# GpSimd operations in pieces of 128x512, mean and distance on ScalarE, and drain queues in another order, in a gated attention kernel with a mixture of experts

## The chip, the core and the metric

The kernel runs on one core of a Trainium2 chip, as one program in which each engine has its own list of instructions: TensorE (PE; its weight loads PEld), VectorE (DVE), ScalarE (ACT), GpSimd (POOL) and SyncE (SP), which here only issues transfers. The lists are kept in step by semaphores alone. The metric is the device time of one execution in microseconds (us), less being better.

## What is computed

`x` and `ctx` are 8 sequences of 256x512, float32. Two stages follow each other.

```python
x = x + tanh(g_xattn) * xattn(layernorm(x), ctx)
x = x + tanh(g_ffn) * ffn(layernorm(x))
# xattn, per sequence: theta, phi, g are 256 -> 128 projections
p   = softmax(theta(ctx).T @ phi(x))              # 512 x 512
t   = g(x) @ p.T                                  # 128 x 512
h   = relu((t - mean(t)) * rsqrt(var(t) + eps) * gamma + beta)   # over all of t
out = out_w @ h + out_b + ctx
# ffn: 8 experts, 2048 tokens of 512 features
w   = golden_weights(sigmoid(x @ Wr / temperature))   # a zone, else the best two
out = sum over e of w[e] * ((silu(x @ Wg[e]) * (x @ Wu[e])) @ Wd[e])
```

## The kernel before

**Attention, in turns.** `turns` calls each engine's `turn(i, has)` for i = -1 to 7. In turn i TensorE starts sequence i (`theta_and_phi`, `score`, `values`) and carries on older ones: `transpose_prob`, `attend` and `mean` for i-1, `variance` and `attention_out` for i-2, `transpose_x` for i-3, `router` for i-5. The mean and variance of `t` run over partitions too: VectorE takes mean and variance of each partition (`statistics_h`, into `mvh`), TensorE multiplies the means by a 128x128 matrix of 1/128 (`mean`, into a column of PSUM), VectorE's `mean_and_spread_h` (L1076) copies the result to `muh` (L1078), subtracts (`dh`, L1080) and adds the squared distance to the partition's variance (`vh`, L1082), and in the next turn TensorE averages `vh` (`variance`, L1430). `z_first` (L1061) and `z_second` normalise, ScalarE's `hid_of` applies the ReLU. `inverse_deviation_h` and `inverse_deviation_2` raise to the power -1/2 on GpSimd, and `normalised_2` (ScalarE) and `transpose_x` prepare the second stage's input.

**Split numbers and block forms.** The experts' products are done in float16 with a high and a low part of each operand (three matmuls per product), and each 2x2-block product is formed from seven products instead of eight. So ScalarE casts the high parts (`x_high`, `x_high_sums`, `w_high_blocks`, `w_high_sums`, `w_high_down`, `hidden_high`) and GpSimd subtracts them for the low parts: `x_low` (L451, up to 128x1024 at once), `w_low_blocks` (L479, 128x1024), `w_low_sums` (L488, 128x2048), `w_low_down` (L494, 128x2048) and `h_low` (L501, 128x512). `x_sums` and `w_sums` form block sums.

**Weights.** 24 matrices, three per expert, pass through one buffer `raw`: SP's `load_raw(n)` waits for `raw_free`, VectorE's `weights_maximum(n)` finds each partition's largest magnitude, TensorE's `spread_maximum(n)` (L1510) brings it to all partitions, VectorE's `weights_scale(n)` (L901) reads it (L904) and derives a power of two in small dependent operations, `raw` is scaled (`w_in_place`: on VectorE for n below 3, L918, on ScalarE after that), split, and freed by GpSimd. `router_weights_scale` (L883) does the same for the router's 512x8 matrix.

**Drain and units.** After the turns each engine has a `drain()`: an order written out by hand in which the end of the attention, the routing and the first two units are interleaved (L567, L784, L1158, L1562). A unit q is half of the rows of one expert for 1024 tokens: `products1` to `products7` on TensorE, `first_products` and `gate..` (Silu) on ScalarE, `sum_..` and `hidden..` on VectorE, low parts on GpSimd. Units 2 to 31 then run in a loop, with the `down` products of the group before among them, which VectorE's `combine` adds to `acc`. Expert weights come from `route_z_of`, `route_distances`, `route_zone`, `route_top`, `route_fallback` and `route_mix`: chains of VectorE operations of 128x64 and less, with Exp on ScalarE between (`route_inhibition`, `route_weights`). Engines run their lists strictly in order, so whatever stands behind a wait waits too.

Of the kernel before, what the change touches and what calls it, by code (L numbers as in the profile page):

```python
# [13 lines left out]
P = 128  # L14
# [19 lines left out]
def build(nc, x, ctx_in, g_xattn, g_ffn, theta_w, theta_b, phi_w, phi_b, g_w, g_b, ln_gamma, ln_beta,  # L34
# [30 lines left out]
    with ExitStack() as stack:  # L65
# [114 lines left out]
        dh = sb("dh", [P, 1])  # L180
        vh = sb("vh", [P, 1])
# [64 lines left out]
        mu_read = sem("mu_read")  # L246
        vh_ready = sem("vh_ready")
# [178 lines left out]
        def _(pool):  # L426
# [24 lines left out]
            def x_low(b):  # L451
                tok = slice(b * P, (b + 1) * P)
                pool.wait_ge(xh_ready, b * 2 + 2)
                nc.gpsimd.tensor_tensor(xl[:, X11, :, tok], xt[:, 0, :, 0, :], xh[:, X11, :, tok], ALU.subtract)
                nc.gpsimd.tensor_tensor(xl[:, X21:X22 + 1, :, tok], xt[:, 1].rearrange("p k j t -> p j k t"),
                                        xh[:, X21:X22 + 1, :, tok], ALU.subtract)
                pool.wait_ge(xhs_ready, b + 1)
                nc.gpsimd.tensor_tensor(xl[:, XT1:XT4 + 1, :, tok], xsum, xh[:, XT1:XT4 + 1, :, tok], ALU.subtract) \
                    .then_inc(xl_ready, 1)
# [19 lines left out]
            def w_low_blocks(n):  # L479
                e, w = n // 3, n % 3  # L480
                h, l = wfh[e % 2][w], wfl[e % 2][w]
                pool.wait_ge(wh_blocks, e * 5 + w * 2 + 1)
                nc.gpsimd.tensor_tensor(l[:, W11:W12 + 1].rearrange("p s k n -> p (s k) n"), raw[:, :, 0:256],
                                        h[:, W11:W12 + 1].rearrange("p s k n -> p (s k) n"), ALU.subtract)
                pool.wait_ge(wh_blocks, e * 5 + w * 2 + 2)
                nc.gpsimd.tensor_tensor(l[:, W22], raw[:, 2:4, 256:512], h[:, W22], ALU.subtract).then_inc(raw_free, 1)

            def w_low_sums(n):  # L488
                e, w = n // 3, n % 3
                pool.wait_ge(wh_sums, e * 2 + w + 1)  # L490
                nc.gpsimd.tensor_tensor(wfl[e % 2][w][:, WS1:WS4 + 1], sums_view(e % 2, w),  # L491
                                        wfh[e % 2][w][:, WS1:WS4 + 1], ALU.subtract).then_inc(wl_ready, 1)

            def w_low_down(n):  # L494
                e = n // 3
                pool.wait_ge(wh_blocks, e * 5 + 5)
                nc.gpsimd.tensor_tensor(wdl[e % 2], raw[:], wdh[e % 2], ALU.subtract).then_inc(wl_ready, 1)
                pool.wait_ge(wl_ready, n + 1)
                pool.sem_inc(raw_free, 1)
# [67 lines left out]
            def drain():  # L567
                inverse_deviation_h(6)
                x_sums(4)
                x_low(4)  # L570
                w_low_down(2)
                inverse_deviation_h(7)
                x_low(5)
                inverse_deviation_2(6)
                low11(0)
                inverse_deviation_2(7)
                x_low(6)
                low22(0)
                low21(0)
                x_low(7)  # L580
                low12(0)
                low11(1)
                low22(1)
                low21(1)
                low12(1)
# [17 lines left out]
        def _(act):  # L603
# [125 lines left out]

            def turn(i, has):  # L730
# [27 lines left out]
                if i == 2:  # L758
                    act.wait_ge(wr_scaled, 1)
                    nc.scalar.activation(wrh, wr_raw[:], ACT.Copy, scale=scale[:, NW:NW + 1]).then_inc(wrh_ready, 1)  # L760
# [6 lines left out]
                if has(0):  # L767
# [5 lines left out]
                    for j in range(TT):  # L773
                        nc.scalar.activation(prob[:, j], prob[:, j], ACT.Copy, scale=rinv[:, j:j + 1]) \
                            .then_inc(prob_ready, 1)
                if i == 2:
# [3 lines left out]
                if has(3):  # L780
                    x_copied(i - 3)
                    x_high(i - 3)

            def drain():  # L784
# [7 lines left out]
                w_high_down(2)  # L792
                route_inhibition(0)
                x_copied(5)
                x_high(5)
                route_weights(0)
                x_high_sums(5)
                gate11(0)
                hid_of(9)
                high11(0)  # L800
                normalised_2(9)
# [10 lines left out]
                gate12(0)  # L812
                x_high_sums(7)
                first_products(1)
                high12(0)
                gate11(1)
# [46 lines left out]
        def _(dve):  # L863
# [19 lines left out]
            def router_weights_scale():  # L883
                dve.wait_ge(wr_spread, 1)
                dve.wait_ge(am_spread, 1)
                nc.vector.tensor_reduce(am_all[:, NW:NW + 1], ps_max_router, AX.X, ALU.max).then_inc(wr_scaling, 1)
                dve.wait_ge(wr_scaling, 1)
# [12 lines left out]

            def weights_scale(n):  # L901
                e, w = n // 3, n % 3
                dve.wait_ge(am_spread, n + 1)
                nc.vector.tensor_reduce(am_all[:, n:n + 1], ps_max(n), AX.X, ALU.max).then_inc(w_scaling, 1)  # L904
# [156 lines left out]
            def z_first(i):  # L1061
                since(dve, hid_ready, i - 2)
                nc.vector.scalar_tensor_tensor(z, tx, muh[:], gamma, ALU.subtract, ALU.mult).then_inc(z1_done, 1)
# [11 lines left out]

            def mean_and_spread_h(i):  # L1076
                dve.wait_ge(mu_mm, i)
                nc.vector.tensor_copy(muh[:], ps_mu).then_inc(mu_read, 1)  # L1078
                dve.wait_ge(mu_read, i * 2 - 1)
                nc.vector.tensor_tensor(dh[:], mvh[:, 0:1], muh[:], ALU.subtract).then_inc(mu_read, 1)  # L1080
                dve.wait_ge(mu_read, i * 2)
                nc.vector.scalar_tensor_tensor(vh[:], dh[:], dh[:], mvh[:, 1:2], ALU.mult, ALU.add).then_inc(vh_ready, 1)  # L1082
# [20 lines left out]
            def turn(i, has):  # L1103
# [33 lines left out]
                if i in (1, 4, 7):  # L1137
                    weights_maximum((i - 1) // 3)
                if has(1):
# [5 lines left out]
                if has(1):  # L1145
                    mean_and_spread_h(i)
# [3 lines left out]
                if i == 1:  # L1150
                    router_weights_scale()
                if i in (1, 4, 7):
                    weights_scale((i - 1) // 3)
                    w_in_place((i - 1) // 3)
                if i == 2:
                    router_weights_low()

            def drain():  # L1158
# [40 lines left out]
                route_top(M2)  # L1199
# [88 lines left out]
            for q in range(2, UNITS):  # L1288
# [5 lines left out]
                if n is not None:  # L1294
                    weights_scale(n)
# [8 lines left out]
                if q == 3:  # L1304
                    route_top(M1)
# [20 lines left out]
        def _(pe):  # L1326
# [297 lines left out]
            for q in range(2, UNITS):  # L1624
# [40 lines left out]
```

## Time and profile before

| | us |
|---|---|
| median of 3 runs (lowest, highest) | 1126.55 (1123.64, 1129.78) |
| the profiled execution: its time | 1127.85 |
| the profiled execution: its span, first to last instruction | 1125.9 |
| TensorE busy in the span | 1077.6 |
| VectorE, GpSimd, ScalarE busy | 671.9, 478.7, 426.2 |

The times are of whole executions, the span is what the trace shows; 1.95 us lie around it. "Busy" of TensorE holds pipelined matmuls whose ends are modelled, so a busy TensorE is not one at its peak. PEclk is the clock granted to TensorE, 1.00 being 2.4 GHz. In the views an arrow out<-in names the tiles written and read, "<-" after a time names what ended a wait, and L with a number is a line of the kernel.

### The profile page before, as it was taken

The numbers are of one execution on the slowest core, as the hardware profiler recorded it, in microseconds if no ns is written. First come the engines' busy times: TensorE is split into PE (matmuls) and PEld (weight loads), VectorE is DVE, ScalarE is ACT, GpSimd is POOL, SyncE is SP. The second block draws the span as 40 slices with busy tenths as digits, with TensorE's granted clock in tenths as the row PEclk, the third lists the DMA queues.
The fourth block names the chain that finished last, engine by engine and source line by source line (L and its number), as shares of the span: only waits on it lengthen the run. The fifth ranks groups of instructions, "written<-read, shape, count | busy, mean of one in ns | idle before, by whom it ended". The sixth has DMA issues, their size and how long they took to land.

```text
span 1125.9 us, 13496 instructions
## 1 busy us (share of the span) xinstructions
PE 1077.6 (96%) x5018; PEld 510.5 (45%) x5018; DVE 671.9 (60%) x1132; ACT 426.2 (38%) x620; POOL 478.7 (43%) x364
## 2 busy tenths in 40 slices
PE   7998877879999999999999999999999999999998
PEld 3554543434444444444444444444444444444443
DVE  4988877867845554555455555555555555554442
ACT  4675764444223432333223332433134313432220
POOL 3478885445332553155315531553155315531110
PEclk9999998989999999999999999999999999999999
DMA  6131101001110111011101110111011101100112
GB/s 206 38 113 38 57 1 38 1 1 38 38 38 1 38 38 38 1 38 38 39 1 38 38 38 1 38 38 38 1 38 38 38 1 38 38 1 1 38 38 75
DMA packets 22064, 39.67 MB, mean 35 GB/s; under 512 B 2672, under 2 KB 3312, under 8 KB 22000
## 3 DMA queue, kind: packets, MB, share of 16 engines
q1 hardware_dynamic: 20864, 38.29, 10.2%
q8 instruction: 40, 0.66, 0.2%
q10 hardware_dynamic: 1136, 0.53, 0.2%
q14 instruction: 24, 0.20, 0.1%
HBM read 34.62 MB, written 4.19 MB: 34 GB/s over the span
## 4 chain that ended last, share of the span: by engine, by line
PE 85%; DVE 9%; issue 3%; POOL 2%; DMA 1%; ACT 1%; SPq 0%; DVEq 0%; POOLq 0%; ACTq 0%
PE bank L1345 16%; PE bank L1348 16%; PE bank L1347 16%; PE bank L1413 10%; PE bank L1414 10%; PE bank L1415 10%; PE bank L1461 2%; PE bank L1472 1%; DVE tiles L976 1%; PE bank L1479 1%; PE bank L1427 1%; DMA out_bc<-in_L_xattn_out_b_dram 1%; PE bank L1450 1%; DVE acc L1089 1%; PE bank L1508 0%
## 5 line engine op out<-in xcount | busy, mean ns | idle before, releaser
L1345 PE MATMUL bank<-xh,wset 128*128 128x512 f16 x896 | 342.1, 382 | 5.6 <-ACT tiles L663 2.9
L1347 PE MATMUL bank<-xl,wset 128*128 128x512 f16 x896 | 341.9, 382 | 0.0
L1348 PE MATMUL bank<-xh,wset 128*128 128x512 f16 x896 | 341.9, 382 | 0.0
L505 POOL TENSOR_TENSOR slot_l<-tiles,slot_h 128x512 f16<-128x512 f32 x128 | 148.1, 1157 | 448.0 <-ACT slot_h L676 447.9
L676 ACT CAST slot_h<-tiles 128x512 f16<-128x512 f32 x128 | 79.1, 618 | 399.9 <-PE bank L1415 170.1
L1413 PE MATMUL bank<-wset,slot_h 128*128 128x512 f16 x512 | 194.8, 381 | 3.8 <-POOL slot_l L505 3.8
L1414 PE MATMUL bank<-wset,slot_h 128*128 128x512 f16 x512 | 194.8, 380 | 0.0
L1415 PE MATMUL bank<-wset,slot_l 128*128 128x512 f16 x512 | 194.6, 380 | 0.0
L1283 DVE SCALAR_TENSOR_TENSOR acc<-bank,coef,acc 128x512 f32<-128x512 f32 x128 | 95.8, 750 | 162.3 <-PE bank L1415 161.3
L981 DVE TENSOR_TENSOR tiles<-bank,tiles 128x512 f32<-128x512 f32 x160 | 110.4, 690 | 83.7 <-PE bank L1348 47.5
L984 DVE SCALAR_TENSOR_TENSOR tiles<-bank,h_scale,tiles 128x512 f32<-128x512 f32 x160 | 119.6, 748 | 60.7 <-PE bank L1348 60.7
L1345 PEld LDWEIGHTS bank<-xh,wset 128*128 128x128 f16 x896 | 88.4, 99 | 110.6 <-ACT tiles L663 3.4
L1348 PEld LDWEIGHTS bank<-xh,wset 128*128 128x128 f16 x896 | 88.1, 98 | 107.3 <-issue 2.7
L1347 PEld LDWEIGHTS bank<-xl,wset 128*128 128x128 f16 x896 | 88.2, 98 | 103.5 <-issue 2.2
L671 ACT ACTIVATE tiles<-tiles,unscale 128x512 f32<-128x512 f32 x96 | 69.0, 719 | 52.4 <-DVE tiles L981 52.4
L1413 PEld LDWEIGHTS bank<-wset,slot_h 128*128 128x128 f16 x512 | 50.3, 98 | 65.5 <-issue 5.8
L1415 PEld LDWEIGHTS bank<-wset,slot_l 128*128 128x128 f16 x512 | 50.2, 98 | 60.9 <-issue 0.8
L1414 PEld LDWEIGHTS bank<-wset,slot_h 128*128 128x128 f16 x512 | 50.3, 98 | 60.7 <-issue 0.8
L491 POOL TENSOR_TENSOR wset<-wset 128x2048 f16<-128x2048 f32 x16 | 65.3, 4084 | 0.0
L999 DVE SCALAR_TENSOR_TENSOR tiles<-bank,h_scale,tiles 128x512 f32<-128x512 f32 x32 | 24.0, 751 | 58.5 <-PE bank L1348 42.3
L639 ACT ACTIVATE raw<-raw,scale 128x2048 f32<-128x2048 f32 x21 | 42.0, 2002 | 42.5 <-DVE scale L875 42.5
L1016 DVE TENSOR_TENSOR tiles<-tiles 128x512 f32<-128x512 f32 x32 | 34.7, 1083 | 38.0 <-ACT tiles L671 37.9
(165 smaller groups left out, 1141.5 us busy)
## 6 DMA issues: line engine op xcount, KB each, us to landing
raw<-in_L_ffn_Wg_dram SPq DMA_DIRECT2D x8, 1024.0 KB, 5.2
raw<-in_L_ffn_Wu_dram SPq DMA_DIRECT2D x8, 1024.0 KB, 5.2
raw<-in_L_ffn_Wd_dram SPq DMA_DIRECT2D x8, 1024.0 KB, 5.2
acc<-in_x_dram SPq DMA_DIRECT2D x8, 512.0 KB, 4.8
out_dram<-acc SPq DMA_DIRECT2D x16, 256.0 KB, 2.0
tiles<-in_ctx_dram SPq DMA_DIRECT2D x7, 512.0 KB, 3.7
tiles<-in_ctx_dram ACTq DMA_DIRECT2D x1, 512.0 KB, 4.2
wset<-in_L_xattn_ln_gamma_dram SPq DMA_DIRECT2D x1, 256.0 KB, 3.9
```

The costliest lines, as they stand in the source:

```text
L505: nc.gpsimd.tensor_tensor(slot_l[:, o], of, slot_h[:, o], ALU.subtract).then_inc(hl_ready, 1)
L671: nc.scalar.activation(tile, tile, ACT.Silu, scale=unscale[:, 3 * e:3 * e + 1]).then_inc(done, 1)
L676: nc.scalar.copy(slot_h[:, slot(s, a, i, b)], of).then_inc(hh_ready, 1)
L981: nc.vector.tensor_tensor(of, ps, used, ALU.add).then_inc(done, 1)
L984: nc.vector.scalar_tensor_tensor(of, ps, h_scale[:, q // 4:q // 4 + 1], used, ALU.mult, ALU.add) \
L1283: nc.vector.scalar_tensor_tensor(acc[:, n], ps_down[t % 4][:], coef[:, e, n:n + 1], acc[:, n], ALU.mult, ALU.add).then_inc(combined, 1)
L1345: nc.tensor.matmul(ps[:], a, xh[:, form_x, k, tok], start=(fresh and k == 0), stop=False, skip_group_check=True)
L1347: nc.tensor.matmul(ps[:], a, xl[:, form_x, k, tok], start=False, stop=False, skip_group_check=True)
L1348: last = nc.tensor.matmul(ps[:], b, xh[:, form_x, k, tok], start=False, stop=(k == 1), skip_group_check=True)
L1413: nc.tensor.matmul(ps_down[t % 4][:], a, wdh[e % 2][:, f, :], start=(n == 0), stop=False)
L1414: nc.tensor.matmul(ps_down[t % 4][:], a, wdl[e % 2][:, f, :], start=False, stop=False)
L1415: last = nc.tensor.matmul(ps_down[t % 4][:], b, wdh[e % 2][:, f, :], start=False, stop=(n == 3))
```

## The change

GpSimd's `x_low`, `w_low_blocks`, `w_low_sums` and `w_low_down` work in pieces of 128x512, only the last piece raising the semaphore. `mean_and_spread_h` is taken out: ScalarE's new `mean_of` squares the distance straight from PSUM into `dh2` and copies the mean to `muh`, and TensorE's `variance` adds two products, of the partitions' variances and of `dh2`. The scaling of the router's weights and of the first three matrices is split: the reading of PSUM stays in its turn, the scaling moves to the next turn, or into the drain. The lists of the drain and of units 2, 3 and 31 get another order.

```diff
@@ x_low, POOL
+                for n in range(0, 4, 2):
+                    last = nc.gpsimd.tensor_tensor(xl[:, XT1 + n:XT1 + n + 2, :, tok], xsum[:, n:n + 2],
+                                                   xh[:, XT1 + n:XT1 + n + 2, :, tok], ALU.subtract)
+                last.then_inc(xl_ready, 1)
@@ w_low_blocks, POOL
+                for k in range(2):
+                    nc.gpsimd.tensor_tensor(l[:, W11 + k], raw[:, 2 * k:2 * k + 2, 0:256], h[:, W11 + k], ALU.subtract)
@@ w_low_sums, POOL
+                for n in range(4):
+                    last = nc.gpsimd.tensor_tensor(wfl[e % 2][w][:, WS1 + n], sums_view(e % 2, w)[:, n],
+                                                   wfh[e % 2][w][:, WS1 + n], ALU.subtract)
+                last.then_inc(wl_ready, 1)
@@ w_low_down, POOL
+                for k in range(KF):
+                    last = nc.gpsimd.tensor_tensor(wdl[e % 2][:, k], raw[:, k], wdh[e % 2][:, k], ALU.subtract)
+                last.then_inc(wl_ready, 1)
@@ drain, POOL
                 x_low(4)
-                w_low_down(2)
                 inverse_deviation_h(7)
+                inverse_deviation_2(6)
                 x_low(5)
-                inverse_deviation_2(6)
...
                 low12(0)
+                w_low_down(2)
@@ mean_of and turn, ACT
+            def mean_of(i):
+                act.wait_ge(mu_mm, i)
+                since(act, var_mm, i - 1)
+                nc.scalar.activation(dh2[:], ps_mu, ACT.Square, bias=mvh[:, 0:1], scale=-1.0)
+                since(act, z1_done, i - 1)
+                nc.scalar.copy(muh[:], ps_mu).then_inc(mu_ready, 1)
...
-                if i == 2:
+                if i == 3:
                     act.wait_ge(wr_scaled, 1)
...
+                if has(1):
+                    mean_of(i)
+                if has(3):
+                    x_copied(i - 3)
+                    x_high(i - 3)
                 if i == 2:
                     w_high_blocks(0)
                 if i == 5:
                     w_high_blocks(1)
-                if has(3):
-                    x_copied(i - 3)
-                    x_high(i - 3)
@@ drain, ACT
                 tx_of(8)
-                w_high_down(2)
+                x_copied(5)
+                mean_of(8)
+                x_high(5)
                 route_inhibition(0)
-                x_copied(5)
-                x_high(5)
                 route_weights(0)
-                x_high_sums(5)
                 gate11(0)
                 hid_of(9)
                 high11(0)
+                x_high_sums(5)
...
                 gate12(0)
+                first_products(1)
                 x_high_sums(7)
-                first_products(1)
                 high12(0)
+                w_high_down(2)
@@ turn, DVE
+                if i == 2:
+                    router_weights_scale()
+                if i in (2, 5):
+                    weights_scale((i - 2) // 3)
+                    w_in_place((i - 2) // 3)
                 if has(1):
                     statistics_h(i)
...
-                if has(1):
-                    mean_and_spread_h(i)
...
                 if i == 1:
-                    router_weights_scale()
+                    router_weights_spread_read()
                 if i in (1, 4, 7):
-                    weights_scale((i - 1) // 3)
-                    w_in_place((i - 1) // 3)
-                if i == 2:
+                    weights_spread_read((i - 1) // 3)
+                if i == 3:
                     router_weights_low()
@@ drain, DVE
                 sum_u2(0)
-                route_distances(0)
-                mean_and_spread_h(8)
                 attention_added(8)
-                x_sums(5)
+                weights_scale(2)
+                w_in_place(2)
                 variance_h(9)
                 z_first(9)
+                route_distances(0)
                 z_second(9)
                 hidden11(0)
+                x_sums(5)
                 statistics_2(8)
...
                 hidden22(0)
-                route_zone(0)
+                sum_12(0)
                 hidden21(0)
-                sum_12(0)
+                hidden12(0)
                 x_sums(7)
                 read_logits(5)
-                hidden12(0)
-                route_top(M1)
+                route_zone(0)
                 sum_u2(1)
...
-                route_top(M2)
+                route_top(M1)
...
-                route_fallback()
+                route_top(M2)
                 sum_12(1)
                 hidden21(1)
+                weights_maximum(3)
+                route_fallback()
+                hidden12(1)
                 route_mix(0)
                 coefficients(0, (0,))
-                hidden12(1)
-                weights_maximum(3)
@@ units, DVE
                 if q == 3:
-                    route_top(M1)
                     route_top(M2)
...
+                if q == UNITS - 1:
+                    hidden21(q)
                 sum_12(q)
-                hidden21(q)
+                if q < UNITS - 1:
+                    hidden21(q)
+                if q == 2:
+                    route_top(M1)
@@ z_first, DVE
+                dve.wait_ge(mu_ready, i - 1)
@@ variance, PE
-                pe.wait_ge(vh_ready, i - 1)
-                nc.tensor.matmul(ps_var, mean_w[:], vh[:], start=True, stop=True).then_inc(var_mm, 1)
+                pe.wait_ge(mu_ready, i - 1)
+                nc.tensor.matmul(ps_var, mean_w[:], mvh[:, 1:2], start=True, stop=False)
+                nc.tensor.matmul(ps_var, mean_w[:], dh2[:], start=False, stop=True).then_inc(var_mm, 1)
@@ units, PE
-                if n is not None:
+                if n is not None and q > 2:
                     spread_maximum(n)
                 products6(q)
+                if q == 2:
+                    spread_maximum(n)
```

## Rows read from the trace of the kernel before

**Rows 1.** Busy us by stretch: PE, PEld, DVE, ACT, POOL, PEclk, DMA
```profile
70.10:87.50 17.40, 17.32 (x76) 10.34 (x75) 16.52 (x29) 13.90 (x28) 14.18 (x15) 1.00 0.42 149
...
87.50:112.20 24.70, 19.59 (x94) 11.16 (x93) 20.83 (x39) 13.25 (x26) 19.14 (x17) 0.93 0.14 43
...
152.60:201.30 48.70, 37.14 (x208) 19.57 (x208) 38.88 (x75) 24.13 (x40) 27.85 (x22) 0.89 0.07 22
201.30:240.00 38.70, 29.40 (x157) 12.91 (x154) 30.90 (x64) 14.33 (x26) 11.85 (x10) 0.87 0.00 1
300.00:1097.00 797.00, 796.67 (x3708) 364.63 (x3708) 427.29 (x680) 263.41 (x340) 302.67 (x202) 1.00 0.08 27
```

**Rows 2.** TensorE's waits from 20, 153, 312 us: total, times, longest
```profile
PE bank L1450 <- DVE slot_l L948: 7.7, 4, 3.2
PE bank L1427 <- DVE tiles L976: 1.9, 1, 1.9
...
PE bank L1519 <- issue: 6.2, 1, 6.2
PE bank L1508 <- DVE acc L1089: 6.1, 2, 3.9
PE bank L1345 <- ACT tiles L663: 2.9, 1, 2.9
PE bank L1432 <- DVE vh L1082: 2.6, 1, 2.6
PE bank L1450 <- DVE slot_l L948: 2.4, 1, 2.4
PE bank L1345 <- DVE tiles L981: 2.1, 1, 2.1
...
PE bank L1413 <- POOL slot_l L505: 3.4, 1, 3.4
```

**Rows 3.** Turn 5, VectorE and GpSimd: start us, us, engine, line
```profile
85.07 6.14 DVE L976 TENSOR_SCALAR tiles<-acc,mv,rstd 128x512 f32<-128x512 f32 x2
...
84.58 2.13 POOL L458 TENSOR_TENSOR xl<-wset,xh 128x1024 f16<-128x1024 f32 x1
86.67 4.26 POOL L491 TENSOR_TENSOR wset<-wset 128x2048 f16<-128x2048 f32 x1
```

**Rows 4.** Two VectorE lines: min/median/max ns, first, last start
```profile
L976 DVE TENSOR_SCALAR tiles<-acc,mv,rstd x16: 529/878/4290, 10.9 to 131.6; 128x512 f32<-128x512 f32 x16
...
L1080 DVE TENSOR_TENSOR dh<-mvh,muh x8: 159/546/4123, 35.7 to 174.4; 128x1 f32<-128x1 f32 x8
```

**Rows 5.** By form: busy us, mean ns | idle ahead, releaser
```profile
L505 POOL TENSOR_TENSOR slot_l<-tiles,slot_h 128x512 f16<-128x512 f32 x128 | 148.1, 1157 | 448.0 <-ACT slot_h L676 447.9
...
L491 POOL TENSOR_TENSOR wset<-wset 128x2048 f16<-128x2048 f32 x16 | 65.3, 4084 | 0.0
...
L1432 PE MATMUL bank<-vh,mean_w 128*128 128x1 f32 x16 | 2.5, 224 | 2.6 <-DVE vh L1082 2.6
```

**Rows 6.** Timeline of VectorE, end of turn 1 and turn 2
```profile
36.38 0.15 DVE L867 TENSOR_SCALAR am_all<-am_all 128x1 f32<-128x1 f32 x1
...
38.28 1.28 DVE L920 TENSOR_SCALAR raw<-raw,scale 128x2048 f32<-128x2048 f32 x1
...
48.72 0.69 DVE L1072 BATCH_NORM_STATS2 sth<-wset 128x6 f32<-128x512 f32 x1 [0.62 <-ACT wset L728]
```

**Rows 7.** Drain, VectorE and ScalarE; loads of raw (KB, us to landing)
```profile
226.42 0.69 DVE L981 TENSOR_TENSOR tiles<-bank,tiles 128x512 f32<-128x512 f32 x1
...
231.82 2.28 DVE L898 TENSOR_REDUCE am<-raw 128x1 f32<-128x2048 f32 x1
...
236.46 0.56 ACT L663 COPY tiles<-bank 128x512 f32<-128x512 f32 x1
...
raw<-in_L_ffn_Wg_dram SPq DMA_DIRECT2D x8, 1024.0 KB, 5.2
```

**Rows 8.** Group by form: ScalarE's table loads ahead of Silu
```profile
L698 ACT ACT_TABLE_LOAD x2 | 2.6, 1283 | 0.0
```

More of the change, by code:

```diff
@@ L179, in build @@
         muh = sb("muh", [P, 1])
-        dh = sb("dh", [P, 1])
-        vh = sb("vh", [P, 1])
+        dh2 = sb("dh2", [P, 1])
         veh = sb("veh", [P, 1])
@@ L245, in build @@
         mu_mm = sem("mu_mm")
-        mu_read = sem("mu_read")
-        vh_ready = sem("vh_ready")
+        mu_ready = sem("mu_ready")
         var_mm = sem("var_mm")
@@ L457, in x_low @@
                 pool.wait_ge(xhs_ready, b + 1)
-                nc.gpsimd.tensor_tensor(xl[:, XT1:XT4 + 1, :, tok], xsum, xh[:, XT1:XT4 + 1, :, tok], ALU.subtract) \
-                    .then_inc(xl_ready, 1)
+                for n in range(0, 4, 2):
+                    last = nc.gpsimd.tensor_tensor(xl[:, XT1 + n:XT1 + n + 2, :, tok], xsum[:, n:n + 2],
+                                                   xh[:, XT1 + n:XT1 + n + 2, :, tok], ALU.subtract)
+                last.then_inc(xl_ready, 1)
             def w_sums(n):
@@ L482, in w_low_blocks @@
                 pool.wait_ge(wh_blocks, e * 5 + w * 2 + 1)
-                nc.gpsimd.tensor_tensor(l[:, W11:W12 + 1].rearrange("p s k n -> p (s k) n"), raw[:, :, 0:256],
-                                        h[:, W11:W12 + 1].rearrange("p s k n -> p (s k) n"), ALU.subtract)
+                for k in range(2):
+                    nc.gpsimd.tensor_tensor(l[:, W11 + k], raw[:, 2 * k:2 * k + 2, 0:256], h[:, W11 + k], ALU.subtract)
                 pool.wait_ge(wh_blocks, e * 5 + w * 2 + 2)
@@ L490, in w_low_sums @@
                 pool.wait_ge(wh_sums, e * 2 + w + 1)
-                nc.gpsimd.tensor_tensor(wfl[e % 2][w][:, WS1:WS4 + 1], sums_view(e % 2, w),
-                                        wfh[e % 2][w][:, WS1:WS4 + 1], ALU.subtract).then_inc(wl_ready, 1)
+                for n in range(4):
+                    last = nc.gpsimd.tensor_tensor(wfl[e % 2][w][:, WS1 + n], sums_view(e % 2, w)[:, n],
+                                                   wfh[e % 2][w][:, WS1 + n], ALU.subtract)
+                last.then_inc(wl_ready, 1)
             def w_low_down(n):
@@ L496, in w_low_down @@
                 pool.wait_ge(wh_blocks, e * 5 + 5)
-                nc.gpsimd.tensor_tensor(wdl[e % 2], raw[:], wdh[e % 2], ALU.subtract).then_inc(wl_ready, 1)
+                for k in range(KF):
+                    last = nc.gpsimd.tensor_tensor(wdl[e % 2][:, k], raw[:, k], wdh[e % 2][:, k], ALU.subtract)
+                last.then_inc(wl_ready, 1)
                 pool.wait_ge(wl_ready, n + 1)
@@ L881, in router_weights_maximum, with router_weights_spread_read @@
                 nc.vector.reciprocal(inv_temp[:], gate_raw[:, 2:3]).then_inc(temp_ready, 1)
-            def router_weights_scale():
+            def router_weights_spread_read():
                 dve.wait_ge(wr_spread, 1)
@@ L886, in router_weights_scale @@
                 nc.vector.tensor_reduce(am_all[:, NW:NW + 1], ps_max_router, AX.X, ALU.max).then_inc(wr_scaling, 1)
+            def router_weights_scale():
                 dve.wait_ge(wr_scaling, 1)
@@ L899, in weights_maximum, with weights_spread_read @@
                                         apply_absolute_value=True).then_inc(am_ready, 1)
+            def weights_spread_read(n):
+                dve.wait_ge(am_spread, n + 1)
+                nc.vector.tensor_reduce(am_all[:, n:n + 1], ps_max(n), AX.X, ALU.max).then_inc(w_scaling, 1)
             def weights_scale(n):
                 e, w = n // 3, n % 3
-                dve.wait_ge(am_spread, n + 1)
-                nc.vector.tensor_reduce(am_all[:, n:n + 1], ps_max(n), AX.X, ALU.max).then_inc(w_scaling, 1)
                 dve.wait_ge(w_scaling, n * 5 + 1)
@@ L1074, in statistics_h @@
                 nc.vector.bn_aggr(mvh[:], sth[:]).then_inc(mvh_ready, 1)
[L1076 to L1082, printed above, removed]
             def attention_added(i):
@@ L1294, in _ @@
                 if n is not None:
+                    weights_spread_read(n)
                     weights_scale(n)
```

## Prediction

> **What bounds the kernel now.** I read the stages first [rows 1]. Between 300 and 1097 us TensorE is busy for 796.67 of 797 us at a granted clock of 1.00 (2.4 GHz): 3708 matmuls, 0.215 us each. There the order of other engines is worth nothing, and only what comes before and after can change. Turn 4 (a turn begins with theta) passes in 17.4 us without a wait; turn 5 takes 24.7 at 0.93, the first stretch of the drain 48.7 at 0.89, the second 38.7 at 0.87. A clock under 1 there is a mix of 2.4 and 1.2 GHz, and it falls in the stretches that hold TensorE's waits.
>
> Then TensorE's own waits by stage [rows 2]. In the turns four waits, 7.7 us, are for VectorE's copy of the transposed probabilities (L948), and 1.9 for `in1` (L976). In the drain: 6.2 at L1519 (the maximum of expert 1's first weights), 6.1 at the output product (VectorE's addition into `acc`), 2.9 for ScalarE's `first_products(1)`, 2.6 for `vh`, 2.4 for L948 again, 2.1 for L981. At the end 3.4 for GpSimd. With the half clock that is what there is to win.
>
> Then why VectorE is late, in turn 5 [rows 3]. Its two L976 start at 85.07 and end at 91.21. GpSimd runs the 1024-wide L458 until 86.71 and the 2048-wide L491 until 90.93. Unhindered an L976 takes 0.53; one took 4.29, and the 128x1 subtraction of `mean_and_spread_h` (L1080) takes from 0.16 to 4.12 [rows 4]. A VectorE operation out of SBUF waits until the running GpSimd operation is over. Two L976 don't fit into the 0.28 between 90.93 and 91.21, so the first got in between L458 and L491.
>
> **The splits.** One 128x512 piece costs 1.157, the 2048-wide whole 4.084 [rows 5]: four pieces are 4.63, 0.54 more, on 24 wholes 13 us over the run. The 1024-wide ones gain one cut each, some 0.2, on 24 of them 5 us. GpSimd stood idle for 448 us ahead of L505, so the 18 us hide there; without that cover they would lengthen the weight chain (a rival). A VectorE operation now waits at most 1.16 instead of 4.1. In turn 5 both L976 should end near 87.5, before TensorE is through theta: the 1.9 goes. A chain of short operations gains less, since each may meet a piece of its own.
>
> **Mean and squared distance.** VectorE loses three small instructions a turn, of which the subtraction alone holds it for 0.16 to 4.12 [rows 4]. ScalarE gains two 128x1 reads of PSUM. The trace has none; above lies the 128x512 copy from PSUM, 0.56 [rows 7], twice 1.1; below is 0, not less, since work is only added. I take 0.4 for the pair, nearer 0 as one column is read, not 512. They stand behind the four probability scalings and ahead of `x_copied`, so TensorE's `variance` of the next turn, behind theta and phi, finds them done; `z_first`, which now waits for them too, comes later still; only `variance(8)`, with no theta ahead, waits: 0.6 instead of 2.6. TensorE gets a second accumulating product, at most 0.224 each of two passes [rows 5], 0.1 to 0.4 a turn; I take 0.14, 1.0 over the turns.
> The Trainium skill (ScalarE: Activation LUTs, Rules for kernel authors) prices a small ACTIVATE at about 0.3 us and would leave cheap arithmetic on VectorE; by it the pair is 0.6, still hidden, and the sum the same.
>
> **First weights in another turn.** The router's and matrix 0's scaling moves from the end of turn 1 to turn 2, ahead of `statistics_h(2)`: from 36.38 (L867) to 39.5 (end of L920), 3.1 us less the 0.3 of the read that stays behind [rows 6]. VectorE had 0.62 idle ahead of L1072 there, and `mean(2)` waits for L1072: TensorE stalls for 2.1 that it did not have. Turn 5 gets the same 2.3 us, but lost them at the end of turn 4, ahead of the copy that stalled TensorE for 3.2; in turn 5 they stand in a VectorE idle time. The load of matrix 1 starts 2 us later, with a turn in hand; the router's halves (L760, L893) move to turn 3, and the first router product stands in turn 5.
>
> **Sum over the turns.** L948's 7.7 falls to about 0.6 (turns 5 and 6): -7.1. L976: -1.9. Half clock in turn 5, 0.07 of 24.7: -1.7. Turn 2: +2.1; the second product: +1.0. Together -7.6.
>
> **Drain up to 201.3.** `variance(8)` -2.0; L948 falls from 2.4 to 0.7, -1.7. `attention_added(8)` moves ahead of `route_distances` and `x_sums(5)`: its part of the 6.1 falls from 3.9 to 1.0. But the distances, now later, hold `route_weights`, the Silu table, `gate11(0)` and `hid_of(9)` in ScalarE's queue, so `attention_out(9)` waits about 3 for `hid`, and its second half 4 to 5: `hidden11(0)`, `x_sums(5)`, `statistics_2(8)` and `sum_w(0)` stand ahead of `attention_added(9)`. `inverse_deviation_2(6)` moves ahead of `x_low(5)` on GpSimd, which keeps `shift_2(9)` from waiting for that low part's sums; `x_low(5)` then waits for `ve2` and is still in time for `x_sums(6)`. Of 48.7 I count 32.5 of TensorE work, 10 of waits, 1.5 of half clock: 44.0, that is -4.7.
>
> **Drain from 201.3 to 240.** TensorE's work is 24.9 (108 matmuls at 0.215, two router products, the maximum). `first_products(1)` moves ahead of `x_high_sums(7)`: the 2.9 goes. `w_high_down(2)` and `w_low_down(2)` move behind `high12(0)` and `low12(0)`; they end some 14 us into this stretch, then SP's load of `raw` (1 MB, 5.2 [rows 7]) and `weights_maximum(3)`. That maximum (2.3, at 231.82) moves ahead of `route_fallback`, `hidden12(1)` and `route_mix`, and TensorE's spread behind `products6(2)`. I expect `raw` at 20, the maximum done at 24, TensorE there at 23: a wait of 1 for 6.2. With 0.7 for `sum_u2(1)` behind `route_zone`, 27.2 for 38.7: -11.5.
>
> **Units 2 and 3.** What moved must still run. Before, 10.6 us passed from `sum_12(1)` (226.42) to the end of `first_products(2)`'s first copy (236.46 and 0.56) [rows 7], under the wait at L1519. Now the same chain (maximum, fallback, mix, coefficients, distances, Exp table, copy) takes some 13.5 and starts with TensorE nearly level: `products2(2)` waits about 3.5, and a wait of that size brings half clock, 2.5 by the second stretch (0.13 of 38.7 is 5.0, on two waits). +6.0. In unit 3 one `route_top` instead of two stands ahead of `sum_22`: -2.1, and I add 0.4 for the first `down` product behind it: -2.5.
>
> **End.** `hidden21(31)` runs ahead of `sum_12(31)`, whose second part waits for the last product; it then waits for ScalarE's gate: 0.6 of the 3.4.
>
> Sum: -7.6 - 4.7 - 11.5 + 6.0 - 2.5 - 0.6 = -20.9. The profiled execution took 1127.85, 1.3 above the median: 1106.95 there, **1106** beside the median.
>
> **Rivals.**
> *The pieces don't let VectorE in* (GpSimd takes the next piece first). For: the pieces follow one another at once. Against: the first L976 of turn 5. L976's 1.9, the 1.7 of clock and some 2 of L948 stay: 1112.
> *The drain's waits come back.* The down weights' chain has 2 to 4 us in hand; each further us stands at TensorE's spread, with 2.5 of half clock, and matrix 4 follows late into unit 3. With 4 us lost there and 2.5 of clock, and 3 more in `attention_out(9)`: 1116.
> *The new waits don't come*: `hid_of(9)` and the copy in unit 2 are ready, +6.0 and 3 of the drain go: 1097.
> *ScalarE reloads its table* (slower). If Square lies outside Exp's set, each turn needs two loads of 1.283 [rows 8] between the scalings and the next theta copy. From 2.5 us in each of eight turns the gain is gone; two loads are 2.57, 20.5 in all, and stalls like turn 5's bring 1.7 of half clock each, 13.6: 1106 + 34 = 1140. Against: Silu has two loads in the run while Exp, Identity, Relu and Copy alternate in every turn with none.
> The Trainium skill (ScalarE: Activation LUTs, What ACT_TABLE_LOAD costs) adds a drain of 1.38 to each load, 2.66; by it 16 loads are 42.6, an estimate from that page, and the rival is 1162; the trace shows only the 1.283.
> *Waits only change place*: 1126.
>
> **How the numbers follow.** Forecast 0.52, for a range of its own from 1100 to 1113 (bounds of the second product, the ScalarE pair and the two new waits). Pieces 0.10, drain 0.18, no new waits 0.14, tables 0.03, no change 0.03. About 0.5%, 5.6 us, is what a measurement of this kernel tells from no change. Faster, below 1121: 0.52 + 0.10 + 0.14 + 0.13 of the drain's case = 0.89; same 0.07; slower 0.04. The range takes in the case without new waits and most of the drain's: 1096 to 1118.
>
> **What would show it.** Right: L976 and small VectorE operations nowhere above about 1.7; turn 5 near 18 us at clock 1.00; a new wait of 2 in turn 2 at `mean`; no 6.2 at L1519 and a wait for `first_products(2)` in its place; four table loads; 300 to 1097 unchanged. Wrong: table loads in every turn, VectorE still waiting through several pieces, a drain as long as before, or waits in the units after 4.

## The result, and the profile after

The changed kernel took 1108.92 us (median of 5 runs, 1107.25 to 1113.88) beside 1126.99 of the kernel before: a ratio of 0.9838, 95% interval 0.9822 to 0.9854. The forecast was 1106, with a range of 1096 to 1118. It was run again later (e12 below): 1108.12, ratio 0.9822 (0.9804 to 0.9839).

Its first profiled execution was the slowest of the five, 1113.88; that of e12 took 1107.10. I cut both at the same points of TensorE's list (starts of theta, of `variance(8)` less its wait, of `products1(1)`, of the first `down` in units 2 and 4, of the last `down`), in us:

| stretch | before | after, first | after, e12 | forecast of the change | e12 less before |
|---|---|---|---|---|---|
| up to theta(1) | 20.12 | 23.77 | 20.07 | 0 | 0.0 |
| turns 1 to 7, up to `variance(8)` | 132.59 | 127.94 | 127.99 | -7.6 | -4.6 |
| drain up to `products1(1)` | 48.58 | 43.89 | 43.56 | -4.7 | -5.0 |
| drain up to unit 2's first `down` | 38.59 | 28.31 | 28.43 | -11.5 | -10.2 |
| up to unit 4's first `down` | 60.24 | 61.08 | 61.06 | +3.5 | +0.8 |
| up to the last 96 `down` products | 800.09 | 799.93 | 799.94 | 0 | -0.2 |
| those products and the end | 25.69 | 26.98 | 24.05 | -0.6 | -1.6 |
| span | 1125.9 | 1111.9 | 1105.1 | -20.9 | -20.8 |

The sum of e12 meets the forecast's almost to the tenth, but four of its rows don't: errors of 3.0 and 1.3 us one way, of 2.7 and 1.0 the other. That they cancel is luck, and by the first profile the sum is -14.0.

The stretches of the first profile that answer to [rows 1]: turn 2, turn 4, turn 5, the drain in two parts, the units (start:end, length, busy us of PE, PEld, DVE, ACT, POOL, granted clock, DMA share, GB/s).

```profile
39.20:58.32 19.12, 17.29 (x69) 9.79 (x68) 14.72 (x35) 13.23 (x29) 9.36 (x9) 0.96 0.16 56
77.20:94.51 17.31, 17.31 (x77) 10.56 (x76) 15.92 (x30) 13.64 (x28) 14.05 (x16) 1.00 0.42 150
94.51:113.17 18.66, 18.09 (x96) 10.81 (x95) 16.93 (x36) 14.01 (x30) 18.48 (x19) 1.00 0.16 58
151.71:195.60 43.89, 34.87 (x212) 19.30 (x212) 30.75 (x70) 22.35 (x43) 23.80 (x26) 0.92 0.00 1
195.60:223.91 28.31, 25.43 (x157) 11.61 (x154) 23.21 (x43) 12.38 (x19) 15.67 (x14) 1.00 0.12 38
300.00:1080.00 780.00, 780.00 (x3634) 357.21 (x3632) 416.04 (x648) 255.98 (x332) 306.09 (x265) 1.00 0.08 28
```

Turn 5 went from 24.7 us at 0.93 to 18.7 at 1.00, and the drain's second part, once at 0.87, has the full clock. Turn 2 is longer than before (16.18 by the starts of theta) and not at the full clock.

TensorE's waits, windows 20:152, 152:312 and 312:1112, beside [rows 2] (total, times, longest):

```profile
PE bank L1461 <- DVE mvh L1093: 3.0, 3, 1.8
PE bank L1471 <- DVE slot_l L966: 1.6, 2, 1.2
...
PE bank L1529 <- DVE acc L1100: 5.3, 2, 4.4
PE bank L1529 <- ACT wset L727: 2.7, 1, 2.7
PE bank L1364 <- DVE tiles L999: 2.6, 4, 1.1
PE bank L1364 <- ACT tiles L667: 2.5, 1, 2.5
PE bank L1540 <- issue: 0.7, 1, 0.7
...
PE bank L1432 <- POOL slot_l L509: 3.3, 1, 3.3
```

The copies (now L966) hold TensorE for 1.6 in place of 7.7, the wait of 6.2 at the spread (now L1540) is 0.7, those at the output product (now L1529) are 4.4, 0.9 and a new one of 2.7 for `hid`, and 2.5 for `first_products(2)` (L667) has come. Those new ones the forecast had put at 4 to 5, 1.0, 3 and 3.5.

In turn 2 VectorE's list shows the moved scaling, from 51.74 to the end of L938, ahead of L1091 and L1093 [rows 6]; TensorE waits for L1093:

```profile
51.74 0.12 DVE L881 TENSOR_SCALAR am_all<-am_all 128x1 f32<-128x1 f32 x1
...
53.28 1.28 DVE L938 TENSOR_SCALAR raw<-raw,scale 128x2048 f32<-128x2048 f32 x1
54.47 0.69 DVE L1091 BATCH_NORM_STATS2 sth<-wset 128x6 f32<-128x512 f32 x1
55.19 0.18 DVE L1093 BATCH_NORM_AGGREGATE mvh<-sth 128x2 f32<-128x6 f32 x1
...
55.43 0.38 PE L1461 MATMUL bank<-mvh,mean_w 128*128 128x1 f32 x2 [1.83 <-DVE mvh L1093]
```

And by form, the pieces, ScalarE's pair and its table loads, beside [rows 5, 8]: busy us, mean ns of one.

```profile
L492 POOL TENSOR_TENSOR wset<-wset 128x512 f16<-128x512 f32 x64 | 72.2, 1158 | 0.0
...
L702 ACT ACT_TABLE_LOAD x2 | 2.6, 1283 | 0.0
L737 ACT ACTIVATE dh<-bank,mvh 128x1 f32<-128x1 f32 x8 | 2.0, 250 | 0.0
L615 ACT ACT_TABLE_LOAD x1 | 1.3, 1283 | 4.4 <-issue 4.4
L843 ACT ACT_TABLE_LOAD x1 | 1.3, 1283 | 0.0
L739 ACT COPY muh<-bank 128x1 f32<-128x1 f32 x8 | 1.2, 155 | 0.0
```

The pair costs 0.25 + 0.155 = 0.405 (0.4 in the forecast), and there are four table loads as before: Square needs none.

### The profile page after: what moved, and what is told of

The parts are those of the page before. It is cut to its first block, busy times and chain, and to the rows that moved or that the text cites. A ratio compares the mean times of both kernels' runs of the same rounds, so it can differ in the third digit from the quotient of the medians.

```text
span 1111.9 us, 13633 instructions
## 1 busy us (share of the span) xinstructions
PE 1076.5 (97%) x5034; PEld 511.7 (46%) x5034; DVE 646.9 (58%) x1108; ACT 427.7 (38%) x636; POOL 491.6 (44%) x460
## 4 chain that ended last, share of the span: by engine, by line
PE 84%; DVE 8%; issue 3%; POOL 3%; ACT 2%; DMA 1%; SPq 0%; DVEq 0%; POOLq 0%; ACTq 0%
PE bank L1364 16%; PE bank L1367 16%; PE bank L1366 16%; PE bank L1432 10%; PE bank L1433 10%; PE bank L1434 10%; PE bank L1482 1%; PE bank L1446 1%; PE bank L1529 1%; POOL xl L457 1%; PE bank L1442 1%; PE bank L1471 1%; DVE nmax L970 1%; PE bank L1493 1%; DMA out_bc<-in_L_xattn_out_b_dram 1%
## 5 line engine op out<-in xcount | busy, mean ns | idle before, releaser
L999 DVE TENSOR_TENSOR tiles<-bank,tiles 128x512 f32<-128x512 f32 x160 | 110.3, 689 | 82.0 <-PE bank L1367 44.6
L675 ACT ACTIVATE tiles<-tiles,unscale 128x512 f32<-128x512 f32 x96 | 69.0, 719 | 48.6 <-DVE tiles L999 48.6
L492 POOL TENSOR_TENSOR wset<-wset 128x512 f16<-128x512 f32 x64 | 72.2, 1158 | 0.0
L1017 DVE SCALAR_TENSOR_TENSOR tiles<-bank,h_scale,tiles 128x512 f32<-128x512 f32 x32 | 24.0, 751 | 65.1 <-PE bank L1367 38.6
```

The costliest lines, as they stand in the source:

```text
L492: last = nc.gpsimd.tensor_tensor(wfl[e % 2][w][:, WS1 + n], sums_view(e % 2, w)[:, n], wfh[e % 2][w][:, WS1 + n], ALU.subtract)
L999: nc.vector.tensor_tensor(of, ps, used, ALU.add).then_inc(done, 1)
```

## The experiments

Medians in us; ratios to the kernel before, of the same chip, with 95% intervals. The kernel before stood at 1128.4 to 1129.6 there, so ratios are compared, with 0.982 to 0.984 for the change.

**e1, the pieces alone.** The kernel before with the four GpSimd edits of the change.

> The kernel before with nothing but GpSimd's operations in pieces of 128x512. Theory (the parts add up, the pieces are worth the waits for a running GpSimd operation): no in1 or small VectorE operation above 1.7 us; the 1.9 at in1 in turn 5 and the 1.7 of half clock behind it go, and some 0.5 of the copies' waits; the copy's 3.2 in turn 5 stays in good part, as matrix 1's scaling still stands ahead of it at the end of turn 4; the drain stays as long as it was. 1127 - 4 = 1123. Rival A (the pieces alone are the whole gain of the turns, and shorten the drain too): 1116 or less. Rival B (GpSimd takes its next piece first, so VectorE still waits through several): 1127, and in1 still up to 4 us.

Measured: 1118.51, ratio 0.9926 (0.9894 to 0.9959): 8 us. Rival B is out: no in1 (x normalised, L976 of the kernel before) takes over 1.51. A is nearer than the theory, which left the drain as it was: in the trace turns 1 to 7 take 128.1 for 132.6, and the drain's two parts 45.9 and 35.9 for 48.6 and 38.6. Yet TensorE's waits of turns 1 to 7 still have the copies.

```profile
PE bank L1456 <- DVE slot_l L954: 7.1, 4, 3.1
```

What went is the wait for in1 (turn 5: 20.76) and the 2.6 that `variance(8)` had waited, of which 1.0 stands again at the next transposition. In the drain's second part the two waits are as before (2.9 and 6.2) and the clock is 0.90 for 0.87.

**e2, the whole operations back in the change.**

```diff
-                for n in range(4):
-                    last = nc.gpsimd.tensor_tensor(wfl[e % 2][w][:, WS1 + n], ...)
+                nc.gpsimd.tensor_tensor(wfl[e % 2][w][:, WS1:WS4 + 1], ...)
...
```

> The changed kernel with GpSimd's operations whole again. Theory: in1 up to 4 us in turn 5 again, theta's or phi's product waits 2 for it, half clock 1.7, and in the drain the whole low parts hold VectorE by another 1 to 2: 1109 + 5 = 1114. Rival A (the order, not the pieces, took VectorE out of GpSimd's way): 1109. Rival B (the pieces are most of the gain): 1118 or more.

Measured: 1116.09, ratio 0.9891 (0.9872 to 0.9910), 6 to 8 us more than the change. In1's line (min/median/max ns, first and last start) has its long one back, and the 1.9 ahead of phi's product in turn 5 too.

```profile
L988 DVE TENSOR_SCALAR tiles<-acc,mv,rstd x16: 530/997/4296, 11.3 to 132.6; 128x512 f32<-128x512 f32 x16
```

The drain is not longer (43.9 and 27.6), other than expected. In the profile the largest part of the loss stands in units 2 and 3, which take 67.2 for 61.1: an operation of 128x64 in the second group's `route_zone` met a whole one of GpSimd and took 3.99 (1.08 in e12), a sum behind it came late, and TensorE waited 2.79 for 0.45. The clock from 230 to 256 us is 0.87; in e12 it is 1.00 over all of these units.

```profile
244.72 3.99 DVE L1255 TENSOR_TENSOR planes<-planes 128x64 f32<-128x64 f32 x1
244.56 4.06 POOL L489 TENSOR_TENSOR wset<-wset 128x2048 f16<-128x2048 f32 x1
251.86 0.45 PE L1358 MATMUL bank<-xh,wset 128*128 128x512 f16 x1 [2.79 <-DVE tiles L993]
```

**e10, pieces of 128x1024.** As the change, with `range(0, 4, 2)` and two forms per piece.

> The changed kernel with GpSimd's pieces twice as large (128x1024, 2.1 us each). Theory (a VectorE operation out of SBUF waits until the running GpSimd operation is over, so the cost grows with its length): in1 up to 2.6 us, the copies' waits in turns 5 and 6 some 0.5 longer, half of what whole operations cost (7): 1109 + 3 = 1112. Rival (any split is enough, since VectorE gets in once between two pieces): 1109. Rival (only pieces of 512 or less let it in): 1116.

Measured: 1112.23, ratio 0.9849 (0.9829 to 0.9869), between the change and e2, as the first theory has it, though its interval meets the change's. The wait in unit 2 lies between too, at 1.70, and units 2 and 3 take 63.7. The same line of in1, in e10, and then in the change, with the copy out of PSUM under it:

```profile
L993 DVE TENSOR_SCALAR tiles<-acc,mv,rstd x16: 529/726/2357, 10.7 to 129.3; 128x512 f32<-128x512 f32 x16
```
```profile
L994 DVE TENSOR_SCALAR tiles<-acc,mv,rstd x16: 529/972/1490, 11.1 to 132.7; 128x512 f32<-128x512 f32 x16
L966 DVE COPY slot_l<-bank x16: 673/680/692, 28.3 to 157.6; 128x512 f32<-128x512 f32 x16
```

Operations of 4.08, 2.14 and 1.16 us stretch in1 to 4.30, 2.36 and 1.49; the copy, which reads no SBUF, is not stretched beside any of them (at most 0.69). The Trainium skill (SBUF — State Buffer, Who interferes with whom) says that VectorE and GpSimd share one pair of ports as an exclusive lock that the first comer holds for its whole instruction, that a `tensor_scalar`, as in1 is, can enter a mode that needs the pair, and that a VectorE instruction with at most one SBUF input outside its two-port modes stays clear of it; the three lengths and the copy agree.

**e11, ScalarE's mean alone.** The kernel before with `mean_of` behind the probability scalings, `mean_and_spread_h` out, and the two-product `variance`.

> The kernel before with nothing but the mean's copy and the squared distance on ScalarE and the second variance product; GpSimd's operations stay whole, every order stays. Theory (as the prediction costed it: variance(8)'s 2.0 is this part's, the second product costs 1.0 over the turns): 1128 - 1 = 1127, variance(8) waits about 0.6. Theory from the runs so far (the subtraction that whole GpSimd operations held is gone, so VectorE's copies come earlier in the turns too): variance(8) under 0.6 and the copies' waits in turns 3, 5, 6 and 7 (7.7 in all) shorter by 2 to 3: 1128 - 4 = 1124. Rival (without pieces the wait moves to the next VectorE operation out of SBUF): 1128.

Measured: 1122.08, ratio 0.9939 (0.9924 to 0.9953): 7 us, more than any theory. TensorE's waits of turns 1 to 7:

```profile
PE bank L1450 <- DVE slot_l L956: 3.3, 3, 2.5
PE bank L1425 <- DVE tiles L984: 1.9, 1, 1.9
```

So the copies of turns 3, 6 and 7 were late by `mean_and_spread_h` (4.5 in all before, 0.8 here): VectorE stood in it for TensorE's mean and then for three operations in a chain, with `attention_added` and the next turn's copies behind. That of turn 5 keeps 2.5 of its 3.2. Turns 1 to 7 are 5.6 shorter in the trace. `variance(8)` waits 0.29: each of the two parts takes that wait away by itself. But here the output product behind it waits 7.2 for 3.9, so that the drain's first part is only 0.8 shorter.

**e5, the mean back on VectorE in the change.** The reverse of e11's edit.

> The changed kernel with the mean's copy, the subtraction and the square back on VectorE, and one variance product. Theory: variance(8) waits some 2 us again with nothing ahead of it, turns 5 to 7 grow by up to 0.5 each as the subtraction meets a piece, attention_out(8) and (9) follow 2 later: 1109 + 3 = 1112. Rival (the second variance product and ScalarE's pair cost as much as they save): 1109 or less. The start of the run (theta(0) to theta(1)) took 12.9 and 13.2 in the two profiles with this layout of small tiles and 14.9 to 16.8 in the four with the new one: if the layout decides that, it is near 13 here and the time is 3 less than said.

Measured: 1110.62, ratio 0.9845 (0.9829 to 0.9862), 1 to 3 above the change by the ratios, with intervals that meet. The theory's place was wrong: `variance(8)` does not wait at all. The copies do:

```profile
PE bank L1471 <- DVE slot_l L958: 5.9, 4, 2.0
```

**e4, the first weights scaled in turn 1 again.**

```diff
-                if i == 2:
-                    router_weights_scale()
-                if i in (2, 5):
-                    weights_scale((i - 2) // 3)
-                    w_in_place((i - 2) // 3)
+                if i == 5:
+                    weights_scale(1)
+                    w_in_place(1)
...
                     weights_spread_read((i - 1) // 3)
+                if i == 1:
+                    router_weights_scale()
+                    weights_scale(0)
+                    w_in_place(0)
```

> The changed kernel with the scaling of the router's weights and of matrix 0 back at the end of turn 1; matrix 1's stays in turn 5. Theory: the wait of 1.8 at the mean product of turn 2 goes with the half clock behind it (turn 2 from 19.1 to 16.2), and turn 5 stays near 18.7: 1109 - 3 = 1106. Rival A (the same VectorE time then stalls a copy of probabilities or the theta product of turn 2): 1109. Rival B (turn 3's wait of 0.7 at its mean grows instead): 1108.

Measured: 1105.69, ratio 0.9796 (0.9776 to 0.9817), as the theory has it. Turn 2 of this kernel:

```profile
38.29:54.67 16.38, 16.38 (x69) 9.51 (x67) 13.82 (x34) 10.49 (x24) 8.73 (x9) 1.00 0.18 65
```

TensorE is busy throughout; turn 3 fell from 18.0 or more to 17.1, and turn 5 stayed at 18.67. This move of the change is a loss of 3 to 5 us for the first weights: turns 1 to 7 take 123.4, beside 126.3 in profiles with the change's turns where turn 2 keeps its clock (e6, e7, e8) and 128.0 in e12.

**e3, the old order of the drain and of units 2, 3 and 31**, on every queue; matrix 2's scaling at the end of turn 7, `mean_of(8)` behind `tx_of(8)`.

> The changed kernel with the drain, units 2 and 3 and the last unit in the order of before on every queue, matrix 2's scaling at the end of turn 7 (the mean and squared distance stay on ScalarE, the pieces stay). Theory: the drain's 15.0 less come back but for variance(8)'s 2.0 and 1 of the copies, and units 2 and 3 lose their 0.8: 1109 + 11 = 1120, with the 6 us wait at the spread of expert 1's first maximum back. Rival (pieces and ScalarE's mean shorten the drain by themselves, the order is worth under 4): 1113.

Measured: 1121.05, ratio 0.9928 (0.9908 to 0.9947): the order is worth 10 to 12 us, more than all else. TensorE's waits from 152 to 300 us:

```profile
PE bank L1526 <- DVE acc L1100: 7.6, 2, 5.4
PE bank L1537 <- issue: 6.2, 1, 6.2
PE bank L1361 <- ACT tiles L667: 2.9, 1, 2.9
```

**e7, `first_products(2)` ahead of the second group's routing** on ScalarE.

> The changed kernel with first_products(2) ahead of route_inhibition(1) and route_weights(1) in ScalarE's queue. Theory: products2(2) waits for that copy alone because it stands behind the second group's routing, so its 2.5 us go: 1109 - 2.5 = 1106.5. Rival (the table load of the exponentials then falls between two Silu, or VectorE's sum_u2(2) behind the distances holds TensorE in the same place): 1109.

Measured: 1106.98, ratio 0.9811 (0.9797 to 0.9826), 1 to 3 less than the change, with intervals that meet. The 2.51 is gone, but 1.91 for a sum of VectorE's came where 0.46 had been (L1001 is the same line as L999 of the change), so that units 2 and 3 are 1.2 shorter in the trace:

```profile
241.28 0.39 PE L1366 MATMUL bank<-xh,wset 128*128 128x512 f16 x1 [1.91 <-DVE tiles L1001]
```

**e8, `attention_out(9)` earlier.**

```diff
@@ drain, ACT
-                gate11(0)
                 hid_of(9)
+                gate11(0)
...
@@ drain, DVE
                 attention_added(8)
-                weights_scale(2)
-                w_in_place(2)
...
                 z_second(9)
+                statistics_2(8)
+                x_sums(5)
+                shift_2(9)
                 hidden11(0)
...
                 statistics_2(9)
+                weights_scale(2)
+                w_in_place(2)
                 x_sums(6)
```

> The changed kernel, in the drain: hid_of(9) ahead of gate11(0) on ScalarE; on VectorE the scaling of matrix 2 behind statistics_2(9), statistics_2(8), x_sums(5) and shift_2(9) ahead of hidden11(0), attention_added(9) right behind it. Theory: the waits of 2.7 and 4.4 at the output product of the drain fall under 1 each, and their half clock goes; VectorE's later work holds TensorE by some 2 more up to unit 2: 1109 - 5 = 1104. Rival (VectorE is full in the drain, so that what is taken from one wait comes back at sum_u2(1), sum_w(1) or the spread of expert 1): 1108.

Measured: 1108.61, ratio 0.9823 (0.9803 to 0.9843): no change, as the rival has it, though the gain is lost at another place than it names. Of 2.7 and 4.4 one wait of 2.82 is left, and `transpose_x(10)` waits for `normalised_2(10)`, whose `shift_2(10)` I had put behind the scaling and `x_sums(6)`:

```profile
174.07 1.13 PE L1529 MATMUL bank<-wset 128*128 128x512 f32 x2 [2.82 <-DVE acc L1100]
...
185.44 1.37 PE L1514 MATMUL bank<-ident,wset 128*128 128x128 f32 x8 [3.69 <-ACT wset L721]
```

**e6, GpSimd waits for both in1 in turn 0** (`pool.wait_ge(in1_ready, CT)` ahead of the scaling of the context).

> The changed kernel, but in turn 0 GpSimd waits for both in1 before it scales the context, so that VectorE's second in1 can't stand behind GpSimd's operations. Theory (the start is lost to that collision, which 0.3 us of landing time decides): theta(0) to theta(1) near 13 in place of 16.8, no in1 above 0.6 there: 1109 - 2.5 = 1106.5. Rival (the start is lost to the later landing of x or to the clock alone): 1109, and 15 or more from theta(0) to theta(1).

Measured: 1108.84, ratio 0.9821 (0.9805 to 0.9836): no difference. The pair of in1 took 1.00 in place of the change's 1.92, yet theta(0) to theta(1) took 14.76, as the four matmuls of phi's first product took 3.78 (1.99 before). The start goes with them: in the six profiles where they take 2.0, theta(1) starts at 19.9 to 20.2, and in the eight where they take 3.4 to 3.8, at 21.7 to 23.8. Below, the product in the change's first profile and in e12; the collision, on which the theory put the whole, is at most the difference of the two waits, 1.25 of the 3.7 us between them.

```profile
13.12 3.78 PE L1446 MATMUL bank<-tiles,wset 128*128 128x512 f32 x4 [2.37 <-DVE tiles L994]
11.86 1.98 PE L1446 MATMUL bank<-tiles,wset 128*128 128x512 f32 x4 [1.12 <-DVE tiles L994]
```

**e12, the changed kernel again.**

> The changed kernel itself once more, beside the same runs of the kernel before. Theory: 1109, a ratio near 0.984; turns 2 and 3 take 18.3 and 18.0, as in the profiles that share their code, and not the 19.1 and 18.9 of its first profile, and theta(1) starts between 20 and 24, since its start differs from one execution to the next. Rival (turns 2 and 3 at part of the clock belong to this kernel): 19.1 and 18.9 again.

Measured: 1108.12 and the column of the table above. Theta(1) starts at 20.07, so the 3.65 of the first profile belong to that execution, not to the change; e7, with the same code up to unit 2, started at 20.05, others at up to 23.79. Turn 3 is 18.04; turn 2 misses my expectation, at 19.96 and a lower clock than in the first profile:

```profile
35.51:55.47 19.96, 18.13 (x68) 10.20 (x67) 14.81 (x35) 13.24 (x29) 10.13 (x10) 0.91 0.15 53
```

Of the nine profiles with this wait of 1.8 in turn 2, five show 18.0 to 18.3 and four 19.1 to 20.0: the clock falls behind it in some executions only.

**e9, what the others pointed to, together**: e4's scaling, e7's copy, e8's order with `sum_w(0)` and `shift_2(10)` ahead of `x_sums(6)` and matrix 2's scaling behind `hidden22(0)`, and at the end

```diff
-            for t in range(8):
-                down(STEPS - 1, t)
...
+            pe.wait_ge(hl_ready, (2 * s + 1) * 4 + 1)
+            for t in range(4):
+                pe.wait_ge(combined, s * 8 + t - 3)
+                down_parts(s, t, (0, 2, 1))
+            pe.wait_ge(hl_ready, (2 * s + 1) * 4 + 3)
+            for t in range(4):
+                down_parts(s, t, (3,)).then_inc(down_mm, 1)
+            for t in range(4, 8):
+                down(s, t)
```

> Four edits together on the changed kernel: the router's and matrix 0's scaling in turn 1, first_products(2) ahead of the second group's routing, the drain's VectorE and ScalarE order as in the run before but with sum_w(0) and shift_2(10) ahead of x_sums(6) and the scaling of matrix 2 behind hidden22(0), and at the end the three ready parts of the first four down products started before the wait for the last low part. Theory (what each still waits for is an order of its own): turns 2 and 3 are 16.2 and 17.1, as with the scaling in turn 1; the drain gains the 2.0 measured and the 3.7 that came back at transposes(10); unit 2 gains 1; at the end TensorE's wait of 3.3 for GpSimd goes, 2 of half clock with it in part: 1109 - 3 - 5.5 - 1 - 4 = 1095.5. Rival (VectorE is full in the drain: what is gained there comes back again before unit 4, and at the end the combining of the first four tiles holds the last four): 1102.

Measured: 1096.71 (5 runs), ratio 0.9711 (0.9691 to 0.9731), the fastest here. The last stage has no wait left. From `variance(8)` to unit 2's first `down` it takes 68.9 in place of 72.0, 3.1 gained of the 5.5 expected; in the drain these waits remain (windows as above, 150:330):

```profile
PE bank L1368 <- DVE tiles L1001: 4.1, 4, 1.9
PE bank L1533 <- DVE acc L1102: 3.7, 2, 2.8
PE bank L1368 <- ACT tiles L667: 1.5, 1, 1.5
```

## Why the prediction held, and where it did not

*Pieces.* The mechanism held: no in1 above 1.50, turn 5 at 18.7 and the full clock. The term "L948's 7.7 falls to about 0.6" was wrong in its cause: the lateness was put down to GpSimd's operations and, in turn 5, to the scaling in turn 4, but the pieces alone leave 7.1 (e1), ScalarE's mean alone 3.3 (e11), the change 1.6. I read the lateness from turn 5, where GpSimd does hold VectorE, and carried it over to turns 3, 6 and 7, where VectorE waited inside `mean_and_spread_h`. In turn 5 the 3.2 is 3.1 with the pieces alone, 2.5 with the mean alone, 1.5 with pieces and moved scaling (e5) and 0.4 in the change. What whole operations cost in units 2 and 3 (e2) is no term of the sum.

*Mean and squared distance.* Sized at 2.0 for `variance(8)` less 1.0 for the second product; alone it is worth 7, 5.6 of it in the turns. The second product is not to be seen: turn 4, with it, is 17.31 for 17.40.

*Parts that overlap.* Pieces alone 8, mean alone 7, order 10 to 12, the moved scaling -3 to -5: the plain sum is 20 to 24, the change 18 to 20 by its ratios. Pieces, mean and moved scaling together, without the order, are e3's 8. The forecast's sum did not allow one wait to two parts at once, which saved it from counting `variance(8)` twice.

*Turns.* -7.6 was forecast, -6.3 is the sum where turn 2 keeps its clock (18.28, as in four of the other kernels), -4.6 and -4.7 where it does not. Three things were missed: the copies keep 1.6 for 0.6, a wait of 0.7 at turn 3's mean is new, and a wait of 1.8 can cost TensorE its clock: 0.8 to 1.7 more. I gave that price to the drain and not to turn 2.

*Drain up to `products1(1)`.* -4.7 forecast, -4.7 and -5.0 found, and its waits too: 2.69 for `hid` (about 3), 4.37 (4 to 5), 0.91 (1.0), `variance(8)` 0.29 (0.6).

*Drain up to unit 2.* -11.5 forecast, -10.2 found. The spread waits 0.73 (1 forecast). Not foreseen: three waits of 0.89, 1.05 and 0.20 for VectorE's sums, of which 0.7 was allowed for. The terms that the forecast names, 24.9, 1 and 0.7, add to 26.6 and not to its 27.2.

*Units 2 and 3.* +3.5 forecast, +0.8 found. `products2(2)` waits 2.5 for 3.5, and the half clock behind it, 2.5 in the sum, did not come in either profile of the change. The -2.5 for unit 3 held: the waits of 2.1 and 0.4 there are gone.

*End.* 0.6 forecast for the order of unit 31; the term failed, as the wait fell only from 3.4 to 3.3. The rest of that row is the clock in the last products, which differs between executions.

Of the rivals, the reload of tables, waits that only change place, and pieces that don't let VectorE in are out by the rows above; so are the drain's old waits (0.7 at the spread) and new waits that don't come (2.7, 4.4 and 2.5 did).

## What to carry to other kernels

Before a wait is put down to the engine that a trace names, undo each suspected cause alone: here two parts, each worth 7 to 8 us by itself, removed partly the same waits. A move that only shifts work on a full engine should go where the trace shows idle time on it in that very turn: the same three microseconds cost nothing at the end of turn 1 and 3 to 5 in turn 2. And where a list is written out by hand, each change of its order gives back part of its gain at the next consumer (e7, e8), so follow it for two or three consumers before it is counted.

## What the runs showed of the hardware that was not expected

Nearly the same instructions at the start, up to theta(1), took from 19.94 to 23.79 us in the profiles, by how long phi's first product took (2.0, or 3.4 to 3.8); where in1's pair met GpSimd's first operation by 0.05 us (11.15 and 11.10), it took 1.92 for 1.00. A wait of TensorE of the same 1.8 us was followed by a granted clock of 0.91, 0.96 or 1.00 in different executions. ScalarE's reads of one column of PSUM cost 0.25 (Square with a bias) and 0.155 (copy). The Trainium skill (ScalarE: Activation LUTs, Rules for kernel authors) puts an ACTIVATE with a bias operand at about 0.3 us before its elements; the Square is 0.05 under it, and the copy, to which the forecast gave the same price, has no bias.
